# One graph layer on one core: x and w on one DMA queue, scales folded into the sums, block 0 ended tile by tile

## The edit

SyncE's queue carries chunk 0, the whole of w, and chunks 1 to 3, in this order; ScalarE's queue carries none. The peak of w is one reduction over both halves. The ones are 2^-14 and a first matmul puts a tiny constant into each sum, so the scales of chunk 0 and of w are the plain reciprocals of the sums, and the kept sums are multiplied by 2^14. The zeros are 11, then 2 between the sums and 4 behind them, where they were 12 and 5. The last row tile of block 0 finishes each column tile's matmuls before the next tile's.

```diff
-WARM = 12
-BRIDGE = 5
+WARM = 11
+BRIDGE = (2, 4)
@@ sync
             for c in range(NC):
+                if c == 1:
+                    sp.dma_start(w_f[:], w_rhs).then_inc(w_loaded, 16)
                 sp.dma_start(x_t[:, cols(c)], xT[:, cols(c)]).then_inc(x_loaded[c], 16)
@@ scalar
-            for k in range(KT):
-                act.dma_start(w_f[:, k, :], w_rhs[:, k, :]).then_inc(w_loaded[k], 16)
             act.wait_ge(scale_w_set, 1)
@@ vector
-            nc.vector.memset(ones[:], 1.0).then_inc(ones_set, 1)
+            nc.vector.memset(ones[:], 1.0 / XTOP).then_inc(ones_set, 1)
+            nc.vector.memset(least[:], TINY).then_inc(ones_set, 1)
...
+            def scale_of_sum(scale, top):
+                return nc.vector.reciprocal(scale, top)
...
-            peak_of_w(0)
             peak_of_x(0)
-            peak_of_w(1)
-            scale_of_x(0)
+            dve.wait_ge(w_loaded, 16)
+            nc.vector.tensor_reduce(peaks_w[:, 0:1], w_f[:], AX.XY, ALU.max,
+                                    apply_absolute_value=True).then_inc(peak_w_done, 1)
+            dve.wait_ge(top_x_done[0], 1)
+            scale_of_sum(scale_x[:, 0:1], sum_x).then_inc(scale_x_set[0], 1)
             dve.wait_ge(top_w_done, 1)
-            scale_of(scale_w[:, 0:1], sum_w).then_inc(scale_w_set, 1)
+            scale_of_sum(scale_w[:, 0:1], sum_w).then_inc(scale_w_set, 1)
...
-            nc.vector.tensor_copy(top_x[:, 0:1], sum_x)
-            nc.vector.tensor_copy(top_w[:, 0:1], sum_w).then_inc(sums_kept, 1)
+            nc.vector.tensor_scalar(top_x[:, 0:1], sum_x, XTOP, None, ALU.mult)
+            nc.vector.tensor_scalar(top_w[:, 0:1], sum_w, XTOP, None, ALU.mult).then_inc(sums_kept, 1)
@@ tensor
-            pe.wait_ge(ones_set, 1)
+            pe.wait_ge(ones_set, 2)
+            for total in (sum_x, sum_w):
+                nc.tensor.matmul(total, ones[:], least[:], start=True, stop=False, skip_group_check=True)
             pe.wait_ge(peak_x_done[0], 1)
-            nc.tensor.matmul(sum_x, ones[:], peaks_x[:, 0:1], start=True, stop=True,
+            nc.tensor.matmul(sum_x, ones[:], peaks_x[:, 0:1], start=False, stop=True,
                              skip_group_check=True).then_inc(top_x_done[0], 1)
-            for k in range(KT):
-                pe.wait_ge(peak_w_done, k + 1)
-                ins = nc.tensor.matmul(sum_w, ones[:], peaks_w[:, k:k + 1], start=(k == 0), stop=(k == KT - 1),
-                                       skip_group_check=True)
-            ins.then_inc(top_w_done, 1)
-            zeros(BRIDGE)
+            zeros(BRIDGE[0])
+            pe.wait_ge(peak_w_done, 1)
+            nc.tensor.matmul(sum_w, ones[:], peaks_w[:, 0:1], start=False, stop=True,
+                             skip_group_check=True).then_inc(top_w_done, 1)
+            zeros(BRIDGE[1])
...
             for jt in range(JT):
                 pe.wait_ge(fh_done, jt // 2 + 1)
-                for it in range(IT):
-                    high_part(0, jt, it)
-                pe.wait_ge(fl_done, jt // 2 + 1)
-                for it in range(IT):
-                    ins = low_part(0, jt, it)
+                if jt == JT - 1:
+                    pe.wait_ge(fl_done, jt // 2 + 1)
+                    for it in range(IT):
+                        high_part(0, jt, it)
+                        ins = low_part(0, jt, it)
+                else:
+                    ...
```

More of the change, by code:

```diff
@@ L93, in graph_layer @@
         peaks_x = sb("peaks_x", [P, NC], F32)
-        peaks_w = sb("peaks_w", [P, KT + 1], F32)
+        peaks_w = sb("peaks_w", [P, 2], F32)
+        least = sb("least", [P, 1], F32)
         top_x = sb("top_x", [P, NC + 1], F32)
@@ L158, in graph_layer @@
         v_loaded = sem("v_loaded")
-        w_loaded = [sem(f"w_loaded{k}") for k in range(KT)]
+        w_loaded = sem("w_loaded")
         misc_loaded = sem("misc_loaded")
@@ L324, in _ @@
             pool.wait_ge(peak_6_done, 1)
-            nc.gpsimd.partition_all_reduce(top_w[:, 1:2], peaks_w[:, KT:KT + 1], P, ADD).then_inc(top_6_done, 1)
+            nc.gpsimd.partition_all_reduce(top_w[:, 1:2], peaks_w[:, 1:2], P, ADD).then_inc(top_6_done, 1)
             load_adj(2)
@@ L546, in scale_of_x @@
                 dve.wait_ge(top_x_done[c], 1)
[L547 to L552, removed]
+                scale_of(scale_x[:, c:c + 1], top_x[:, c:c + 1]).then_inc(scale_x_set[c], 1)
+            def scale_of_sum(scale, top):
+                return nc.vector.reciprocal(scale, top)
             def w_low(k):
@@ L588, in small_peak @@
                 dve.wait_ge(v_copied, 1)
-                nc.vector.tensor_reduce(peaks_w[:, KT:KT + 1], w6[:], AX.XY, ALU.max,
+                nc.vector.tensor_reduce(peaks_w[:, 1:2], w6[:], AX.XY, ALU.max,
                                         apply_absolute_value=True).then_inc(peak_6_done, 1)
```

## What the kernel has to compute

```python
h = x @ W_sa
s_left, s_right = h @ a_sa[0, :256], h @ a_sa[0, 256:]
e = where(adj != 0, exp(-leaky_relu(s_left[:, None] + s_right[None, :], 0.01)), 0)
x_a = (e / (sum(e, axis=1, keepdims=True) + 1e-5)) @ h
x_b = adj @ (x @ W_gcnb) + b_gcnb
attn_a = sigmoid(concat([adj @ x, x], axis=1) @ Wa.T + ba)      # one column each
attn_b = sigmoid(concat([adj @ x, x], axis=1) @ Wb.T + bb)
out = layernorm(x + sigmoid(attn_a * x_a + attn_b * x_b))
```

## The kernel as it stood

| | |
|---|---|
| median of 3 runs | 185.29 us |
| profiled execution, its own time | 184.86 us |
| profiled execution, span | 182.8 us |
| TensorE matmul busy | 173.0 us (95%) |
| VectorE busy | 145.0 us (79%) |
| ScalarE busy | 118.2 us (65%) |
| chain that ended last: TensorE / DMA / VectorE | 88% / 4% / 3% |
| mean granted TensorE clock | 0.983 |

### Its profile

The page is one execution under the profiler, slowest core; times in us unless marked ns, Lnnn a source line. Parts: engine busy times, 40 slices in busy tenths (PEclk is TensorE's granted clock), DMA queues, the critical chain, the costliest instruction groups (busy, mean ns, idle before and its releaser), DMA issues.

```text
span 182.8 us, 4066 instructions
## 1 busy us (share of the span) xinstructions
PE 173.0 (95%) x1472; PEld 139.4 (76%) x1472; DVE 145.0 (79%) x309; ACT 118.2 (65%) x205; POOL 19.1 (10%) x32
## 2 busy tenths in 40 slices
PE   7699999999999999999999999999999999999960
PEld 2335464688888887888888888888888888888840
DVE  1589989779998760979987949799694888999783
ACT  2067918499965737769639694991895949827340
POOL 0032200031122100000040000003000000040111
PEclk9969999999999999999999999999999999999996
DMA  5949880589999994900002000000110000003011
GB/s 137 412 127 159 144 161 0 112 225 212 214 213 214 200 212 102 380 0 2 4 0 115 0 0 0 0 0 0 56 59 4 0 5 0 0 0 120 20 37 57
DMA packets 5790, 16.92 MB, mean 93 GB/s; under 512 B 1280, under 2 KB 2064, under 8 KB 5648
## 3 DMA queue, kind: packets, MB, share of 16 engines
q0 software_dynamic: 2304, 8.39, 24.0%
q1 hardware_dynamic: 3184, 7.82, 12.3%
q10 hardware_dynamic: 288, 0.52, 1.0%
HBM read 23.01 MB, written 2.11 MB: 137 GB/s over the span
## 4 chain that ended last, share of the span: by engine, by line
PE 88%; DMA 4%; DVE 3%; issue 2%; ACT 0%; POOLq 0%; POOL 0%; ACTq 0%; DVEq 0%
PE gcn L924 15%; PE gcn L926 15%; PE att L934 15%; PE att L936 14%; PE att L940 14%; PE att L861 8%; PE gcn L861 4%; DMA w_f<-in_w 4%; PE gcn L829 1%; DVE x_t L694 1%; DVE stats L705 0%; DVE x_parts L701 0%; PE gcn L869 0%; PE gcn L848 0%; PE gcn L871 0%
## 5 line engine op out<-in xcount | busy, mean ns | idle before, releaser
L934 PE MATMUL att<-r_hi,f_hi 128*128 128x257 f16 x256 | 61.5, 273 | 0.0
L936 PE MATMUL att<-r_lo,f_hi 128*128 128x256 f16 x256 | 61.4, 272 | 0.0
L924 PE MATMUL gcn<-r_hi,adj 128*128 128x258 f16 x256 | 60.0, 273 | 0.4 <-ACT x_parts L417 0.4
L501 DVE SCALAR_TENSOR_TENSOR f<-f,cap,adj 128x512 f32<-128x512 f32 x64 | 45.0, 746 | 19.3 <-ACT f L351 17.6
L926 PE MATMUL gcn<-r_lo,adj 128*128 128x258 f16 x256 | 59.8, 272 | 0.0
L940 PE MATMUL att<-r_hi,f_lo 128*128 128x257 f16 x256 | 44.4, 273 | 0.0
L351 ACT ACTIVATE f<-sl_wide,expo_b 128x512 f32<-128x512 f32 (+1 forms) x64 | 42.5, 714 | 1.4 <-DMA sl_wide<-sl_dram 1.4
L510 DVE TENSOR_TENSOR f_lo<-f,f_hi 128x1024 f16<-128x1024 f32 x32 | 39.0, 1220 | 2.9 <-ACT f_hi L358 2.1
L358 ACT CAST f_hi<-f 128x1024 f16<-128x1024 f32 x32 | 33.1, 1035 | 9.5 <-PE att L940 5.1
L924 PEld LDWEIGHTS gcn<-r_hi,adj 128*128 128x128 f16 (+1 forms) x256 | 24.9, 97 | 4.1 <-issue 0.7
L940 PEld LDWEIGHTS att<-r_hi,f_lo 128*128 128x128 f16 x256 | 24.9, 97 | 3.5 <-DVE f_lo L510 0.3
(11 more groups left out here) (114 smaller groups left out, 143.1 us busy)
## 6 DMA issues: line engine op xcount, KB each, us to landing
adj<-in_adjT POOLq DMA_DIRECT2D x16, 512.0 KB, 7.1
x_r<-in_xrows SPq DMA_DIRECT2D x1, 2048.0 KB, 7.8
out_dram<-x_r SPq DMA_DIRECT2D x3, 512.0 KB, 2.7
x_t<-in_xT SPq DMA_DIRECT2D x2, 512.0 KB, 6.5
sl_wide<-sl_dram SPq DMA_DIRECT2D x1, 768.0 KB, 5.5
x_t<-in_xT SPq DMA_DIRECT2D x1, 640.0 KB, 8.1
w_f<-in_w ACTq DMA_DIRECT2D x2, 256.0 KB, 5.6
out_dram<-x_r SPq DMA_DIRECT2D x4, 128.0 KB, 1.8
```

The costliest lines, as they stand in the source:

```text
L501: nc.vector.scalar_tensor_tensor(out=f_32[:, jt % SF, :], in0=f_32[:, jt % SF, :], scalar=cap[:, jt:jt + 1], in1=adj[:, bass.ds((b * JT + ...
L924: nc.tensor.matmul(gcn[it][:, 0:GC], a, r_hi[:, jt, G0:RC], start=(jt == 0), stop=False, skip_group_check=True)
L934: nc.tensor.matmul(att[it][:, 0:HC], f, r_hi[:, jt, 0:HC], start=(jt == 0), stop=False, skip_group_check=True)
L936: nc.tensor.matmul(att[it][:, 0:D], f, r_lo[:, jt, 0:D], start=False, stop=False, skip_group_check=True)
```

## Measured

New time over old: 0.9851, so faster.

The changed kernel takes 182.39 us (median of 4 runs, 182.34 to 183.08) against 185.20 us of the kernel before in the same comparison (184.68 to 186.14). The ratio is 0.9851, with a 95% interval of 0.9805 to 0.9897: faster by 1.5%. The profiled execution took 182.42 us with a span of 180.3 us, 2.5 us less than before.

The account below looks back on a forecast made before the run. TensorE has almost no idle time from about 10 us, so an earlier first x product, held by the second half of w, shortens the whole; 1.3 (start) + 0.5 (clock) + 0.5 (seam) = 2.3 us, giving 183.0 us, range 182.0 to 184.5.

Parts of the forecast that it names:

- an earlier scale of w: Start of the kernel: chunk 0 and w sent first bring the scale of w near 7.9 us, 1.3 us gained.
- the seam: End of block 0: ending by tile removes TensorE's wait for the first copy, 0.44 us before L924, returning 0.5 us.
- a cap of 0.8 us: First x products: chunk 1's high part ends 5.0 us after the scale of w, so TensorE can use 0.8 us at most.
- 918 KB by the rates of the trace, about 5.3 us, say 6.0 with landing: Loads at the start: chunk 0 and w alone in at about 5.3 us, 6.0 with landing delay and VectorE's remaining chunk-0 peak.
- the peak (7.33 us for 7.2): VectorE at the start: one 1024-column reduction of 1.21 us ends the peak of w near 7.2 instead of 8.36 us.
- the scale (7.97 for 7.9): Start of the kernel: scale of w ready near 7.9 us, after the earlier peak and one scale operation less.
- The clock term: Products of chunk 0: new zeros fill TensorE's waits of 0.94 and 0.62 us, avoiding granted clock 0.50; counted as 0.5 us.
- the undivided reduction: Peak of w on VectorE: one reduction of 1024 columns, priced at 1.21 us.
- The folded scale: Scale at the start: dropping the second scale operation takes another 0.2 us.
- The way to slower that was named: Loads: one queue ramps up more slowly, w lands after 8 us, the clock falls anyway, about 186.3 us; slower 0.04.

## Afterwards

### Why the prediction was right

The prediction was 183.0 us (182.0 to 184.5) from three terms: 1.3 us from an earlier scale of w, 0.5 us from a clock that stays up, 0.5 us from the seam. The measured time is 182.39 us against 185.20. In the profiles the terms are 1.21, 0.51 and 0.78 us, together the 2.5 us by which the span shrank. That the sum is close owes something to luck: the 0.5 us of the clock was picked below a cap of 0.8 us without a row that gives it, and an undersized seam made up for a slightly oversized start.

**The main cause is the order of the loads.** Chunk 0 and w go first on one queue. Before, the second half of w landed at 7.65 us and the scale of w was set at 9.18 us; after, w is complete at 6.1 us and the scale set at 7.97 us. With that order alone, all else as before, the kernel took 182.75 us against 185.22 (ratio 0.987, 0.9834 to 0.9907), nearly the whole gain; the scale was set at 7.55 us there, and the clock stayed up. The step "918 KB by the rates of the trace, about 5.3 us, say 6.0 with landing" held, and so did the peak (7.33 us for 7.2) and the scale (7.97 for 7.9). The bandwidth did not change (385 GB/s with two queues, 383 with one, from 4.0 to 6.5 us); what changed is which bytes came first. The single queue is not the only way to an early w: with w whole on a second queue and all else as in the change, both loads landed together at 5.7 to 5.9 us, w no later but chunk 0 1.2 us later than on one queue; the scale was set at 8.49 us and the kernel took 183.05 us. So beside the other parts of the change the one queue is worth 0.66 us.

**The clock term was right in size and in cause.** It was said that filled waits keep TensorE at 2.4 GHz, and that the splitting of chunk 1 would cap the gain. The granted clock was 0.50, that is 1.2 GHz, from 9.2 to 12.5 us before, and 1.00 there after. Behind a wait of 0.22 us before the first product of x, the next wait of a TensorE matmul on record is for chunk 1's low part at 14.40 us; the prediction had named its high part as the cap. From the scale to the adj products, the start of the second stage, it takes 24.96 us (7.97 to 32.93) instead of 25.47 (9.18 to 34.65), 0.51 us less. With the zeros behind the first 11 left out the clock fell again and the kernel took 183.54 us; three more zeros in the kernel before, and nothing else, gave 184.29 us against 185.25. But the zeros are not the only means: with the loads reordered and the old zeros kept, none of TensorE's waits between the zeros and the adj products was longer than 0.2 us, and the clock stayed up. Nor must every wait be filled: with the three more zeros TensorE still waited 1.11 us for chunk 0's peak, only the wait for the peak of w fell from 0.62 to 0.18 us, and the clock stayed up all the same. Which wait brings the clock down was not settled.

**The seam was undersized.** 0.5 us was taken from the 0.44 us wait for the first copy and "a little more". TensorE stood 0.60 us before block 1's first matmul, counted from the pace of block 0's last ones (69.81 to 70.41 us), and about 0.1 us more before the second tile part. With the seam alone the kernel took 184.53 us, and the part behind the start of the adj products shrank by 0.72 us, with the whole change by 0.78.

**What the prediction passed over.** It counted the undivided reduction at its right price, 1.21 us, but did not say that it is a loss: with the order alone, where the halves are reduced as they land, the peak of w ended 1.27 us after chunk 0's peak, at 6.73 us, instead of 7.33, and the adj products started 0.45 us earlier than with the whole change. Order and seam without the merged reduction, the folded scales and the new zeros took 182.11 us; w in halves in the changed kernel, with fewer zeros, 181.99 us. Both lie below the change's 182.39, with overlapping intervals. The profiles started the adj products at 32.79 and 33.02 us against 32.93, the second behind zeros that ran at half rate. So an advantage of the halves over the change as a whole is likely and not shown. The folded scale itself is worth 0.18 us, as forecast (0.2).

**The rest of the distance** from 183.0 to 182.39 us is mostly the kernel before. The terms account for 0.2 us of the 0.6 (2.5 for 2.3). Of the other 0.4 us, 0.3 us come from its median of 185.20 us, which lies that much above the execution whose rows were read (184.86 us), while the changed kernel's median is that of its profile; and 0.1 us from the 185.29 us that the sum was taken from. Its executions spread over 2 us (184.22 to 186.31 in one comparison of 19), with a mean granted clock of 0.975 to 0.976 in the seven above 186 us and 0.981 to 0.988 in the others; with three more zeros they did not (184.19 to 184.86). What sets the median above the profiled one was not shown.

The way to slower that was named, a single queue that ramps up more slowly, did not occur: 175 GB/s against 163 up to 4.0 us. Its sum was off, too: with w in after 8 us, a reduction of 1.21 us ends past 9.2 us, 0.85 us later than before and not 0.6, and no row leads to the 186.3 us.

### What to carry to other kernels

Where two loads stand between the start and the first work, put them alone at the head of one queue, in the order of use: they take the same bytes per second, but the first can be worked on while the second comes. Cut the last of them on that queue, and its reduction, so that little work is left when its last byte lands: here the peak of w was ready 0.6 us sooner. And price TensorE's idle stretches twice, once as the wait and once by the granted clock of the matmuls behind it.

### What the runs showed of the hardware

The granted clock in the table of stretches reads 1.00 from the start of every span here, yet in the changed kernel the first zeros' weight loads stand 0.43 us apart up to 5.58 us:

```profile
4.73 0.15 PEld L832 LDWEIGHTS gcn<-warm 128*128 128x128 f16 x1 [0.28 <-issue]
5.16 0.15 PEld L832 LDWEIGHTS gcn<-warm 128*128 128x128 f16 x1 [0.28 <-issue]
```

The four later zeros, from 7.63 us on, follow one another in 0.21 us. One column a cycle, which the later pace gives at 2.4 GHz, makes 512 columns in 0.43 us the 1.2 GHz level. The rise is not in the record, only later changes are. The Trainium skill, "TensorE: Matmul & The Clock Gate", section "Seeing it yourself", warns that recorded clock events are not always reliable and should be cross-checked; the trace agrees, and the distance of the matmuls is the check.

The moment of that first rise differs between executions of similar kernels: between 5.6 and 6.9 us in the profile of the changed kernel, and only behind 9.4 us in the profile of the same kernel with the old seam, whose start is the same. Where it is late, TensorE's own zeros delay the sum of w (the scale was set at 8.59 us there instead of 7.97).

The way in which w was cut mattered on a shared set of DMA engines: as two transfers of 256 KB beside x it was complete at 7.65 us, as one of 512 KB near 6.0 us. On one queue behind chunk 0 the cut did no harm: the two halves were in by 5.8 us (4.0 and 4.2 us after their issues at 1.2 and 1.6 us). Whether the number of transfers or the length of their rows does it was not tried.
